# A transposed load of q issued four tiles ahead instead of two, with two more buffers laid over spent ones

## What was changed

Two more buffers for the transposed q are laid over the two `qn` buffers of the first pass. In the second pass the load of q is issued for tile t+4 instead of t+2, and four tiles are loaded before it begins; tiles 2 and 3 first wait until the last two stores from `qn` have landed, since they overwrite it. Each buffer has a semaphore of its own. The clearing of `E_sb` is moved four instructions up in the setup. The diff also takes out copies of the functions `h_sync`, `ln_stats` and `h_vector` that a later definition of the same name replaces, so that they never ran; they are left out here.

```diff
-    qn = [A(f"qn{i}", [P, HID], BF16) for i in range(2)]
+    _qs, _qe = nc.bump_sbuf(2 * HID * 2, "left", align_bytes=128)
+    qn = [nc.alloc_sbuf_tensor_at(f"qn{i}", [P, HID], BF16,
+                                  offset=_qs + i * HID * 2) for i in range(2)]
     qTt = [A(f"qTt{i}", [P, HID], BF16) for i in range(2)]
+    qT4 = qTt + [nc.alloc_sbuf_tensor_at(f"qTal{i}", [P, HID], BF16,
+                 offset=_qs + i * HID * 2) for i in range(2)]
...
             em.dma(sync, f"dY{i}", t, yscr[t * P:(t + 1) * P, :], att[i][:])
-            if t + 2 < NT:
-                em.wait(sync, f"dQS{(t + 2) % 2}", t + 2)
+            if t + 4 < NT:
+                em.wait(sync, f"dQS{(t + 4) % 2}", t + 4)
                 for jx in range(4):
-                    em.dma(sync, f"dQT{(t + 2) % 2}", (t + 2, jx),
-                           qTt[(t + 2) % 2][:, jx * P:(jx + 1) * P],
-                           qscr[(t + 2) * P:(t + 3) * P, jx * P:(jx + 1) * P],
+                    em.dma(sync, f"dQT{(t + 4) % 4}", (t + 4, jx),
+                           qT4[(t + 4) % 4][:, jx * P:(jx + 1) * P],
+                           qscr[(t + 4) * P:(t + 5) * P, jx * P:(jx + 1) * P],
                            transpose=True)
...
+            v.memset(E_sb[:], 0.0)
             v.memset(gTx[:], 0.5)
             v.memset(vbq[0][:], 1.0)
             v.memset(vbq[1][:], 1.0)
-            v.memset(E_sb[:], 0.0)
...
-            em.wait(pe, f"dQT{t % 2}", (t, 3))
+            em.wait(pe, f"dQT{t % 4}", (t, 3))
...
-                                 qTt[i][pbase:pbase + 64, (h // 2) * P:(h // 2 + 1) * P],
+                                 qT4[t % 4][pbase:pbase + 64, (h // 2) * P:(h // 2 + 1) * P],
...
-        for c in range(min(2, NT)):
-            em.wait(sync, f"dQS{c % 2}", c)
+        for c in range(min(4, NT)):
+            lbl = c if c < 2 else NT - 4 + c
+            em.wait(sync, f"dQS{c % 2}", lbl)
             for jx in range(4):
-                em.dma(sync, f"dQT{c % 2}", (c, jx),
-                       qTt[c % 2][:, jx * P:(jx + 1) * P],
+                em.dma(sync, f"dQT{c % 4}", (c, jx),
+                       qT4[c % 4][:, jx * P:(jx + 1) * P],
                        qscr[c * P:(c + 1) * P, jx * P:(jx + 1) * P],
                        transpose=True)
```

More of the change, by code:

```diff
@@ L375, in h_sync @@
             em.dma(sync, f"dY{i}", t, yscr[t * P:(t + 1) * P, :], att[i][:])
-            if t + 2 < NT:
-                em.wait(sync, f"dQS{(t + 2) % 2}", t + 2)
+            if t + 4 < NT:
+                em.wait(sync, f"dQS{(t + 4) % 2}", t + 4)
                 for jx in range(4):
-                    em.dma(sync, f"dQT{(t + 2) % 2}", (t + 2, jx),
-                           qTt[(t + 2) % 2][:, jx * P:(jx + 1) * P],
-                           qscr[(t + 2) * P:(t + 3) * P, jx * P:(jx + 1) * P],
-                           transpose=True)
@@ L383, in h_sync @@
[L383 to L521, removed]
-                em.wait(sync, f"dQS{(t + 2) % 2}", t + 2)
-                for jx in range(4):
-                    em.dma(sync, f"dQT{(t + 2) % 2}", (t + 2, jx),
-                           qTt[(t + 2) % 2][:, jx * P:(jx + 1) * P],
-                           qscr[(t + 2) * P:(t + 3) * P, jx * P:(jx + 1) * P],
-                           transpose=True)
-            if t + 2 < NT:
-                em.dma(sync, f"dX2{i}", t + 2, xA[i][:, 0:HID],
-                       xin[(t + 2) * P:(t + 3) * P, 0:HID])
-                em.dma(sync, f"dX2h{i}", t + 2, xA[i][:, HID:D],
-                       xin[(t + 2) * P:(t + 3) * P, HID:D])
-        elif tag == "ffnl":
-            q, s, oh = it[1], it[2], it[3]
-            k = unit_idx(q, s, oh)
-            par = k % 2
-            if k >= 2:
-                pq, ps, po = units[k - 2]
-                em.wait(sync, "pF", (pq, ps, po, QT - 1))
-            em.wait(sync, "dWC", NMAT - 1)
-            for kk in range(8):
-                em.dma(sync, f"dWT{par}", (q, s, oh, kk),
-                       wrt[par][:, kk * HID:(kk + 1) * HID],
-                       wbf[s - 1, oh * HID:(oh + 1) * HID, kk * P:(kk + 1) * P],
-                       transpose=True)
-        elif tag == "fina":
-            q, j = it[1], it[2]
-            t = q * QT + j
-            em.wait(sync, f"dY{t % 2}", t)
-            if (q, j) not in ((0, 0), (0, 1)):
-                pj = (q, j - 2) if j >= 2 else (q - 1, j + QT - 2)
-                em.wait(sync, "vFF", (pj[0], pj[1], "fout"))
-            em.dma(sync, f"dYL{j % 2}", (q, j), yld[j % 2][:],
-                   yscr[t * P:(t + 1) * P, :])
-        elif tag == "finb":
-            q, j = it[1], it[2]
-            t = q * QT + j
-            em.wait(sync, "vFF", (q, j, "fout"))
-            em.dma(sync, f"dOUT{j % 2}", (q, j), out[t * P:(t + 1) * P, :],
-                   ftmp[j % 2][:])
@@ L563, in ln_stats @@
-    def ln_stats(v, bn, ag, src):
-        v.bn_stats(bn[:, 0:6], src[:, 0:512])
-        v.bn_stats(bn[:, 6:12], src[:, 512:1024])
-        v.drain()
-        v.bn_aggr(ag[:], bn[:, 0:12])
-    def h_vector(em, v, it):
-        tag = it[0]
-        t = it[1] if len(it) > 1 else None
-        i = t % 2 if isinstance(t, int) else None
-        if tag == "a1_v_st":
-            i4 = t % 4 if NT % 4 == 0 else t % 2
-            em.wait(v, f"dX{i4}", t)
-            em.wait(v, f"dXh{i4}", t)
-            if t >= 4:
-                em.wait(v, "aA1", (t - 4, "rs"))
-            ln_stats(v, bnA[i], ag4[i4], xA4[i4])
-            em.ms(v, "vA1", (t, "st"))
-        elif tag == "a1_v_hb":
-            i4 = t % 4 if NT % 4 == 0 else t % 2
-            em.wait(v, "aA1", (t, "rs"))
-            if t >= 4:
-                em.wait(v, "pA1", (t - 4, "trhb"))
-            v.tensor_scalar(hb4[i4][:], xA4[i4][:], ag4[i4][:, 0:1], rs4[i4][:],
-                            ALU.subtract, ALU.mult)
-            em.ms(v, "vA1", (t, "hb"))
-        elif tag == "a1_v_hT":
-            i4 = t % 4 if NT % 4 == 0 else t % 2
-            em.wait(v, "pA1", (t, "trhb"))
-            if t >= 4:
-                em.wait(v, "pA1", (t - 4, "mm_q1"))
-            pT = pbT if t % 2 == 0 else pbT2
-            v.tensor_copy(hT4[i4][:].rearrange("p (k c) -> p k c", k=8),
-                          pT[:].rearrange("p (k c) -> p k c", k=8))
-            em.ms(v, "vA1", (t, "hTev"))
-        elif tag == "a1_v_vb":
-            em.wait(v, "pA1", (t, "mm_v"))
-            if t >= 2:
-                em.wait(v, "pA1", (t - 2, "mm_E"))
-            v.tensor_copy(vbq[i][:].rearrange("p (h c) -> p h c", c=65)[:, :, 0:64],
-                          pb[1][:].rearrange("p (h c) -> p h c", c=64))
-            em.ms(v, "vA1", (t, "vbev"))
-        elif tag == "a1_v_Eacc":
-            em.wait(v, "pA1", (t, "mm_E"))
-            v.drain()
-            ii = v.tensor_tensor(E_sb[:], E_sb[:], pb[2 + i][:, 0:260], ALU.add)
-            em.op_ms(ii, "vA1", (t, "Eacc"))
-        elif tag == "a1_v_qn2":
-            em.wait(v, "aA1", (t, "expq1"))
-            if t >= 2:
-                em.wait(v, f"dQS{t % 2}", t - 2)
-            v.reduce_sum(qs[i][:].rearrange("p (h o) -> p h o", o=1),
-                         qe[i][:].rearrange("p (h c) -> p h c", h=HEADS),
-                         axis=AX.X)
-            v.drain()
-            v.reciprocal(rq[i][:], qs[i][:])
-            v.drain()
-            for h in range(HEADS):
-                v.tensor_scalar(qn[i][:, h * DH:(h + 1) * DH],
-                                qe[i][:, h * DH:(h + 1) * DH],
-                                rq[i][:, h:h + 1], SCALE, ALU.mult, ALU.mult)
-            em.ms(v, "vA1", (t, "qn2"))
-        elif tag == "mid":
-            v.drain()
-            for h in range(HEADS):
-                pbase, fo = (h % 2) * 64, (h // 2) * 65
-                v.reciprocal(sInv[pbase:pbase + 64, h // 2:h // 2 + 1],
-                             E_sb[pbase:pbase + 64, fo + 64:fo + 65])
-            v.drain()
-            for h in range(HEADS):
-                pbase, fo = (h % 2) * 64, (h // 2) * 65
-                v.tensor_scalar(ctx[pbase:pbase + 64, (h // 2) * DH:(h // 2 + 1) * DH],
-                                E_sb[pbase:pbase + 64, fo:fo + 64],
-                                sInv[pbase:pbase + 64, h // 2:h // 2 + 1],
-                                None, ALU.mult)
-            em.ms(v, "vMID", "ctx")
-        elif tag == "a2_v_o2ev":
-            flow2.append(it + (pend[("a2_p_o2", it[1])][0][0],))
-        elif tag == "a2_v_att":
-            g = pend[("a2_p_wo", it[1])]
-            flow2.append(it + (g[0][0], g[1][0]))
-        elif tag == "a2_v_scev":
-            flow2.append(it + (pend[("a2_p_sc", it[1])][0][0],))
-        elif tag == "ffnp":
-            q, s, oh, j = it[1], it[2], it[3], it[4]
-            got = pool_take(pos, 1)[0]
-            ep = evac_pos[("ffnv", q, s, oh, j)]
-            pool.append([got[0], ("vF", (q, s, oh, j)), ep])
-            pend[("f", q, s, oh, j)] = (got[0], got[1])
```

(53 more changed lines are left out.)

## What the kernel has to compute

```python
h = layernorm(x)
q, k, v = h @ Wq, h @ Wk, h @ Wv          # 8 heads of 64
q = softmax(q, over the 64 of a head) * 64**-0.5
k = softmax(k, over the 4096 tokens)
context = k^T v                           # 64 x 64 per head, needs all tokens
x = x + layernorm((q @ context) @ Wo + bo)
u = layernorm(x)
g = top-2 of softmax(u @ centroids^T)     # 16 experts, dense gating
y = u + sum_e g_e * (u @ Wr_e^T + br_e) + (u @ Ws_0^T + u @ Ws_1^T + bs) / 2
out = x + layernorm(y)
```

## Where the time went without the edit

| | before |
|---|---|
| time, us, median of 2 runs (lowest, highest) | 3414.41 (3252.39, 3576.43) |
| the profiled execution: its time / its span, us | 3248.24 / 3246.6 |
| spans of the 8 cores, us | 3210.8 to 3246.6 |
| PE busy | 2508.4 us (77%) |
| DVE busy | 1568.1 us (48%) |
| chain that ended last, by engine | PE 64%, SyncE's queue 11%, DVE 9%, DMA 8% |
| largest line of that chain | L1334 (experts' matmuls) 54% |
| issue to landing of `qscr<-qn`, median | 4.2 us |
| issue to landing of `yscr<-att`, median | 4.1 us |
| issue to landing of `xA<-xin` on SyncE's queue, median | 3.4 us |

### Its profile

One profiled execution on the slowest core, in us unless ns is written; L12 is line 12 of the kernel. 1 busy time (PEld: TensorE's weight loads), 2 busy tenths in 40 slices (PEclk: granted clock), 3 DMA queues, 4 the chain that ended last, 5 costly groups with the idle time before them and its releaser, 6 DMA issues.

```text
span 3246.6 us, 37898 instructions; the slowest of 8 cores (3210.8 to 3246.6 us)
## 1 busy us (share of the span) xinstructions
PE 2508.4 (77%) x11886; PEld 1113.1 (34%) x11886; DVE 1568.1 (48%) x2850; ACT 113.0 (3%) x353; POOL 15.4 (0%) x29
## 2 busy tenths in 40 slices
PE   4234445234889899959889997798899977999995
PEld 1111122012344344414444443243344433444442
DVE  3233343176556544466455444765454445444445
ACT  0000010000000000000000000000000000000000
POOL 0000000000000000000000000000000000000000
PEclk9666767656999999979999998899889988999997
DMA  4855556931343343342444334343323343333344
GB/s 95 112 95 85 88 101 102 116 88 59 78 93 80 77 95 76 77 146 66 93 91 93 74 77 99 114 86 76 91 68 69 77 112 87 77 76 77 76 78 130
DMA packets 689554, 287.92 MB, mean 89 GB/s; under 512 B 651825, under 2 KB 658993, under 8 KB 688212
## 3 DMA queue, kind: packets, MB, share of 16 engines
q1 hardware_dynamic: 674964, 230.90, 30.8%
q0 software_dynamic: 5184, 42.01, 10.2%
q10 hardware_dynamic: 9216, 12.59, 1.4%
HBM read 134.39 MB, written 75.50 MB: 65 GB/s over the span
## 4 chain that ended last, share of the span: by engine, by line
PE 64%; SPq 11%; DVE 9%; DMA 8%; issue 3%; DVEq 3%; another core or an unknown queue 2%; ACT 0%; POOL 0%; ACTq 0%; POOLq 0%
PE pb L1334 54%; SPq L79 11%; DMA qscr<-qn 5%; PE pb L1206 2%; PE pb L1217 2%; PE pb L1276 2%; PE pb L1230 2%; DVEq L856 1%; DMA wrt<-wbf 1%; PE pb L1323 1%; DVE ftmp L1080 1%; PE pbT L1192 1%; DMA cen_st<-cen 1%; DVE ftmp L1077 1%
## 5 line engine op out<-in xcount | busy, mean ns | idle before, releaser
L1334 PE MATMUL pb<-wrt,uT 128*128 128x512 bf16 x9216 | 2057.2, 385 | 81.1 <-DMA wrt<-wbf 79.7
L1334 PEld LDWEIGHTS pb<-wrt,uT 128*128 128x128 bf16 x9216 | 905.2, 99 | 1190.5 <-issue 203.0
L1054 DVE SCALAR_TENSOR_TENSOR racc<-pb,gAll,racc 128x512 f32<-128x512 f32 x1024 | 757.6, 750 | 942.7 <-PE pb L1334 925.3
L1217 PE MATMUL pb<-wvb,hT 128*128 128x512 bf16 x256 | 73.5, 439 | 210.8 <-DVEq L64 210.8
L1054 DVE SCALAR_TENSOR_TENSOR racc<-pb,halfc,racc 128x512 f32<-128x512 f32 x128 | 96.1, 751 | 126.1 <-PE pb L1334 126.1
L904 DVE TENSOR_REDUCE qs<-qe 128x8 f32<-128x512 f32 x32 | 21.9, 686 | 245.3 <-DMA qscr<-qn 206.9
L1192 PE MATMUL pbT<-eye,hb 128*128 128x128 bf16 x256 | 31.7, 307 | 112.8 <-DVEq L64 112.4
L1217 PEld LDWEIGHTS pb<-wvb,hT 128*128 128x128 bf16 x256 | 26.4, 107 | 252.3 <-issue 231.6
L1276 PE MATMUL pb<-wob,o2b 128*128 128x512 bf16 x256 | 75.3, 451 | 45.9 <-DVEq L64 45.9
L1318 PE MATMUL pb<-brx,gTx 18*128 18x512 bf16 x64 | 28.6, 447 | 77.8 <-DVE racc L1049 45.4
L892 DVE CAST vb<-pb 128x512 bf16<-128x512 f32 x32 | 22.2, 694 | 125.2 <-PE pb L1217 123.2
(11 more groups left out here) (104 smaller groups left out, 883.5 us busy)
## 6 DMA issues: line engine op xcount, KB each, us to landing
wbf<-wr POOLq DMA_DIRECT2D x16, 2048.0 KB, 33.3
xA<-xin SPq DMA_DIRECT2D x96, 256.0 KB, 3.4
wrt<-wbf SPq DMA_TRANSPOSE x1152, 2.7
yscr<-att SPq DMA_DIRECT2D x32, 512.0 KB, 4.1
yld<-yscr SPq DMA_DIRECT2D x32, 512.0 KB, 4.2
out<-ftmp SPq DMA_DIRECT2D x32, 512.0 KB, 2.8
xA<-xin ACTq DMA_DIRECT2D x32, 256.0 KB, 26.4
qscr<-qn ACTq DMA_DIRECT2D x32, 128.0 KB, 4.2
```

What stands on the lines that cost most here:

```text
L1054: ii = v.scalar_tensor_tensor(rsl, pb[bk][:], gcol, rsl, ALU.mult, ALU.add)
L1217: last = pe.matmul(pb[1][:], hT4[i4][:, kk * P:(kk + 1) * P], wvb[:, kk * HID:(kk + 1) * HID], start=(kk == 0), stop=(kk == 7))
L1334: last = pe.matmul(pb[bk][:], uT[:, kk * NTOK + tt * P:kk * NTOK + (tt + 1) * P], wrt[par][:, kk * HID:(kk + 1) * HID], start=(kk == 0), s ...
```

## Expected

The prediction took the chain to stay with the experts' matmuls (54%) and SyncE's queue (11%), with q loads bounding nothing. From 3250 us, 0 us gained and 3 us lost gave 3253 us, range 3237 to 3272.

## Measured

About level: a run takes 0.44% less time than it did.

| | before | after |
|---|---|---|
| time, us, median (lowest to highest), runs | 3250.33 (3229.91 to 3604.05), 38 | 3235.64 (3218.81 to 3608.9), 39 |
| ratio of after to before, 95% interval | | 0.9956 (0.9941 to 0.9971) |
| profiled execution: time / span, us | 3248.24 / 3246.6 | 3226.04 / 3224.4 |

The change makes the kernel 0.44% faster (0.29% to 0.59%), about 14 us (9 to 19). It is within 2%, but clear of noise. Executions in which one die ran at a lower clock reach 3600 us for either kernel; the ratio leaves them out, and the two runs of before that were known first held one of them.

What follows compares the result with a forecast made beforehand.

Steps and rivals of the forecast that it cites:

- A deeper prefetch was to remove 0 us: Second pass: loads of transposed q land 2.6 us after issue and bound nothing, so loading earlier takes 0 us off the path.
- SyncE was to issue the same transposes at the same places of its order: Later quarters: four transposes at unchanged places, so the chain keeps 54% in experts' matmuls and 11% in SyncE's queue.
- The price of a load was put down as zero: Second pass: q for tile 2, issued at 670.2, is there long before its matmul near 688 us; 0 us gained.
- The eight added loads at the start were to cost about 3 us: Start of second pass: eight transposes take 10 us of SyncE's queue once, of which 3 us are lost in the total.
- not by 19: Start of second pass: the store of y of tile 0 and the reload of x for tile 2 come 19 us later.
- the loads were taken to wait for the last store of the normalized q: Start of second pass: tiles 2 and 3 wait for the last qn stores, issued until 653.0 and landed at 657 us.
- The estimate for tile 3: Start of second pass: tile 3 may wait 2 to 4 us, while tile 2's reload lands near 699 us, in time.
- the rival of 4 x 19 us: Four pairs that run alone: the 19 us delay returns in each, 76 us, giving 3326 us; slower by over 2%: 0.04.
- Within 2%: Whole kernel: time changes by at most 2% either way, chance 0.94; faster by over 2% had 0.02.

## Review

### Why the prediction was wrong

The main cause: the change takes the transposed loads of q for two tiles out of SyncE's queue at the one place in the third quarter of experts where they stood ahead of the weight loads of a unit (64 of the experts' matmuls), and issues as many at the start of the second pass, where SyncE had time to spare. That unit went from 28.5 to 17.5 us (medians over eight cores), and the third quarter from 614.6 to 602.8 us; the kernel became 0.44% faster (0.29% to 0.59%).

- **A deeper prefetch was to remove 0 us, since nobody waits for q: right as far as it goes.** In the profile after, too, TensorE's only long wait before the matmuls with q that a semaphore ended was for VectorE (32.8 us, where the second pass starts), not for a transfer. With the four-tile distance kept and eight unread transposes put back at tiles 28 and 29, the unit took 27.8 us again; with the old distance and the loads of tiles 30 and 31 left out it took 17.7 us. The distance as such is worth 2 us or so, in the first quarter (543.4 to 543.9 us in three kernels with four tiles, 545.8 and 546.0 in two with two tiles), and nothing else that can be seen.
- **In the later quarters SyncE was to issue the same transposes at the same places of its order, so that the queue's share of the chain stays: this step failed.** It followed the loop's body and not its end. With `t + 4 < NT` for `t + 2 < NT`, tiles 28 and 29 no longer issue a load, so two of the 22 tiles of loads that were issued beside the experts' units are gone from there. That took one wait of 7.7 to 9.5 us for weights off every core.
- **The price of a load was put down as zero, because its consumer never waits.** Its price is what stands behind it in the queue. A load of q for one tile is four transposes of about 1.25 us of issue each. Two tiles' transfers form a block of 14 to 15 us with the loads of q, and of 4.6 us without. Eight weight loads take 10.3 us to issue, and the last lands 2.7 us later, 13.0 us in all; the unit that runs meanwhile takes 14.2 us. So the queue idles 3.9 us per unit, and the loads may start another 1.2 us late before TensorE has to wait: 5.1 us for a block. The short block just fits; the long one is some 10 us too long by this sum, and TensorE waited 8.5 us for the weights on the profiled core (7.7 to 9.5 on the eight). Behind the wait it ran at half speed for some us, which cost about 1.8 us more (core 1, whose wait was 9.1 us and whose unit grew by 11.0). With 20 plain loads of 2 KB each in place of the transposes, 11.9 us of issue for 40 KB, the unit took 27.8 us as well. So it is the queue's time that counts, not bytes.
- **The eight added loads at the start were to cost about 3 us: wrong, they cost nothing that shows (1 us at most).** The store of y of tile 0 did move back against the first matmul with q, by 12.3 us (from 13.2 to 25.5 us behind it) and not by 19: the loads were taken to wait for the last store of the normalized q, but those of tile 2 need only the one before it, and they began 4.8 us ahead of that matmul, not 0.5 us behind it. The normalization step of tile 2, just ahead of the sum with the reloaded x, starts 43.1 us behind that matmul in both kernels. The estimate for tile 3 stacked medians of landing times on a path with a few us of slack, and the rival of 4 x 19 us, a delay that every pair hands on, didn't come about at all.
- **"Within 2%" was right, the sign of the small difference wasn't:** 3253 us was predicted, in a range from 3237, and 3235.64 us measured. One unit's 11 us lie inside the measured 9 to 19 us, and the first quarter adds 2 us; the rest of the 14 us isn't placed.

The whole price of the loads of q beside the experts shows when tiles 10 to 31 do without them: 97 us, a ratio of 0.9705 (0.9672 to 0.9738). Nine of the eleven pairs' blocks hit a unit. The first pair of the second and of the third quarter falls into the long first unit, where the closing layernorm of the quarter before runs: that unit took 89.4 and 89.3 us with the loads, and 88.4 and 88.7 us without. So a pair's loads cost 97 / 9 = 10.8 us where they are exposed, and the one pair that the change takes out was an exposed one.

Whether the loads of q would be free on ScalarE's queue wasn't tried. The Trainium skill ("DMA: Bandwidth & Descriptors", section "Silent corruption: two transposing streams in flight at once") says that DMA transposes issued from SP and from ACT can corrupt each other when they are in flight together, and here SyncE's weight loads are transposes as well; no run here shows it.

### What to carry to other kernels

In an in-order queue, price a transfer by what is issued behind it and not by who waits for its data: add up the issue times between two loads that an engine does wait for, and compare the sum with that engine's work on one buffer. When a prefetch distance changes, write down what the first and the last iterations issue; here moving two tiles' loads from the end, where the queue was full, to the start, where it was idle, was 11 of the 13 us that could be placed. A queue's share of the chain (11% of 3247 us, some 350 us) isn't what can be won there: with 22 of the 32 tiles' loads of q gone the share fell to 2%, and the time by 3%, since TensorE itself took the place on the chain.

### What the runs showed of the hardware that was not expected

- A transposed load of 128 x 128 bf16 takes SyncE's queue about 1.25 us to issue, a plain one of 128 rows of 16 bytes 0.5 to 0.7 us (5.14 and 6.76 us for ten). One transposed load of 32 KB costs the queue more than two plain reloads of x of 256 KB each, which took 1.05 us together.
- A wait of 8 to 9 us costs more than itself, since TensorE's clock is lower behind it. In the kernel with the four-tile distance and eight transposed loads of q put back, the clock was 1.00 of full speed while the block was issued and for the first part of the idle time, then 0.55 and 0.60, as windows of that kernel show (window, its us, us of TensorE busy, matmuls, granted clock, share of DMA, GB/s):

```profile
2318.00:2322.00 4.00, 3.46 (x17) 1.00 0.73 200
2322.00:2326.00 4.00, 0.00 (x0) 1.00 0.46 103
2326.00:2330.00 4.00, 0.03 (x1) 0.55 0.44 99
2330.00:2334.00 4.00, 4.00 (x12) 0.60 0.45 102
2334.00:2338.00 4.00, 4.00 (x20) 1.00 0.47 106
```

  Full speed is 2.4 GHz, so 0.55 and 0.60 are means of stretches at that level and at 1.2 GHz. From 2330 to 2334 us the engine did 12 matmuls, and 20 in the next 4 us.
- Two cores of one execution of the kernel before (2 and 3) were held at a granted clock of 0.81 for 162 us, with TensorE busy all the time, and took 27 us longer over that quarter than the other six. The cause is open.
- One unit's length repeats to 0.3 us over eight cores where no transfer is late (17.4 to 17.7 us), while the spans of the cores of one execution differ by 35 us (3189.4 to 3224.4 us); most of that is there before the second pass starts (642 to 686 us). A gain of 0.3% is read from such a unit, not from the total.
